# Sampling weights of a deformable convolution made by line and spread by products

**Profiler page.** How to read it: one execution, slowest core, us unless ns; L and a number is a source line. 1 busy time by engine, 2 the same in 40 slices (tenths; PEclk the granted TensorE clock), 3 DMA queues, 4 the chain that set the end, 5 groups by cost and what they waited for, 6 DMA issues and landing times.

```text
span 448.8 us, 11527 instructions; the slowest of 8 cores (440.2 to 448.8 us)
## 1 busy us (share of the span) xinstructions
PE 382.6 (85%) x5088; PEld 207.9 (46%) x5088; DVE 269.7 (60%) x361; ACT 174.3 (39%) x242; POOL 22.4 (5%) x30
## 2 busy tenths in 40 slices
PE   0469999999999999999999997788688477787893
PEld 0344333333333333334455555553467267676683
DVE  1869977589999666661006921167674957567520
ACT  1054422432244332422311312405578765857420
POOL 2200000000000000004000000000370000000000
PEclk9989999999999999999999999999688755788887
DMA  8714300000000000067000000000321100001011
GB/s 215 223 53 144 134 1 1 0 1 2 1 1 2 0 1 1 1 184 252 0 1 1 1 1 0 2 1 2 74 49 29 31 3 3 4 4 24 7 32 43
DMA packets 13114, 17.23 MB, mean 38 GB/s; under 512 B 9610, under 2 KB 10858, under 8 KB 12040
## 3 DMA queue, kind: packets, MB, share of 16 engines
q1 hardware_dynamic: 12616, 15.25, 11.6%
q10 hardware_dynamic: 448, 1.21, 1.0%
HBM read 13.89 MB, written 1.49 MB: 34 GB/s over the span
## 4 chain that ended last, share of the span: by engine, by line
PE 74%; DVE 13%; issue 4%; DMA 3%; ACT 3%; SPq 0%; DVEq 0%; ACTq 0%
PE psum L743 38%; PE psum L789 18%; PE psum L868 4%; PE psum L1064 4%; PE psum L1135 4%; DMA x_raw<-x 3%; DVE hat L1808 3%; DVE dist L1797 2%; ACT dist L1433 2%; PE psum L886 1%; PE psum L927 1%; DVE val L512 1%; DVE own L1704 1%; DVE stats L1728 1%; PE psum L825 1%
## 5 line engine op out<-in xcount | busy, mean ns | idle before, releaser
L743 PE MATMUL psum<-outer_terms,u 64*64 64x512 f32 x768 | 89.4, 608 | 0.0
L743 PE MATMUL psum<-v_terms,u 64*64 64x512 f32 x768 | 86.9, 597 | 2.6 <-issue 2.6
L743 PEld LDWEIGHTS psum<-v_terms,u 64*64 64x64 f32 x768 | 30.3, 135 | 56.2 <-issue 56.2
L743 PEld LDWEIGHTS psum<-outer_terms,u 64*64 64x64 f32 x768 | 29.9, 131 | 56.2 <-issue 56.2
L1433 ACT ACTIVATE dist<-psum 128x1024 f32<-128x1024 f32 x36 | 36.3, 1029 | 13.2 <-PE psum L998 13.2
L1797 DVE TENSOR_SCALAR dist<-dist 128x1024 f32<-128x1024 f32 x36 | 24.8, 690 | 21.5 <-ACT dist L1433 21.5
L1281 ACT ACTIVATE xm<-xm 128x2048 f32<-128x2048 f32 x8 | 15.4, 1919 | 55.9 <-DVE xm L1623 55.9
L1275 ACT ACTIVATE sm<-psum 128x1024 f32<-128x1024 f32 x16 | 18.1, 1131 | 45.2 <-PE psum L743 45.2
L1064 PE MATMUL psum<-hat,win 64*64 64x144 f32 x512 | 29.9, 354 | 6.8 <-DVE val L512 4.4
L927 PE MATMUL psum<-zeros 128*128 128x256 f32 x62 | 18.9, 464 | 18.0 <-DMA x_raw<-x 16.8
L789 PE MATMUL psum<-ht,w3s 64*64 64x512 f32 x288 | 32.9, 589 | 0.0
(11 more groups left out here) (170 smaller groups left out, 496.6 us busy)
## 6 DMA issues: line engine op xcount, KB each, us to landing
raw<-x SPq DMA_DIRECT2D x4, 1024.0 KB, 11.8
x_raw<-x SPq DMA_DIRECT2D x3, 1024.0 KB, 12.3
w3s<-w SPq DMA_DIRECT2D x1, 2304.0 KB, 10.5
x_raw<-x SPq DMA_DIRECT2D x2, 512.0 KB, 15.9
x1t<-xm SPq DMA_DIRECT2D x16, 64.0 KB, 2.1
out<-outt SPq DMA_DIRECT2D x14, 64.0 KB, 2.4
later_w4s<-w ACTq DMA_DIRECT2D x1, 864.0 KB, 5.5
offd<-offp SPq DMA_DIRECT2D x8, 54.0 KB
```

The source lines that it names most:

```text
L743: mm = pe.matmul(by_rows(to, PAIR_W), u4[half, i, v, K - 1 - j if mirrored else j, :], of[half, region, row:row + CHUNK, cols], start=star ...
```

**Old kernel.**

| | us |
|---|---|
| median of 2 executions | 463.67 (450.63 and 476.72) |
| profiled execution, its time | 450.63 |
| its span in the profile (slowest core, core 5) | 448.8 |
| spans of the 8 cores | 440.2 to 448.8 |
| PE, DVE, ACT busy over the span | 382.6, 269.7, 174.3 |
| granted PE clock, mean: cores 4 and 5 | 0.917, 0.923 |
| granted PE clock, mean: the six others | 0.958 to 0.968 |

**Reference program.**

```python
x = x + L0(gn(x))        # residual 3x3 convolutions at three scales, two deconvolutions
x = x + L1(gn(x))        # deformable 3x3 convolution, gn = group normalisation

# L1, for each image position (h, w) and tap k = (ky, kx):
offsets = conv3x3(x, w_off) + b_off              # 18 channels: dy, dx of 9 taps
py, px  = h - 1 + ky + dy,  w - 1 + kx + dx
val     = bilinear(x, py, px)                    # four neighbours, weights (1-wy)(1-wx), ...
out     = einsum("bckhw,ock->bohw", val, w_def)
```

**Patch.** Hats are made once per axis and line of the window, for all taps of a step in two parts (20 bfloat16 products, one absolute value and one DVE operation for each part): a 64-partition row of them holds both axes, three tap columns and eight lines. A unit is then eight float32 products of 256 columns with a 0/1 table, which spread the hats to the 64 window positions; ACT copies the x axis out of PSUM (128x512), and DVE multiplies it with the y axis read from PSUM. The two halves of the offset convolution stand next to each other, and the first six lots of windows are turned behind them. The order of units, groups, sums and turned windows is set by one list over all units; the far-offset count is made early, by DVE; the idle PE products between the units of the first step are gone.

```diff
-GROUPS_AT = {0: [0], 1: [1], 3: [2], 5: [3], 7: [4], 8: [5]}
-WEIGHED_AT = {6: [0, 1, 2], 7: [3, 4, 5], 8: [6, 7, 8]}
-WEIGHED_LAST = {1: [0, 1], 3: [2, 3], 5: [4, 5], 7: [6, 7], 8: [8]}
+FIRST_UNIT = [UNITS * (1 + s) for s in range(STEPS)]
+GROUPS_AFTER = {FIRST_UNIT[s] + g: (s, g) for s in range(STEPS) for g in range(GROUPS)}
+COMPACTS_AFTER = {5: 2, 8: 3, 14: 4, 17: 5, 23: 6, 26: 7}
+EARLY_COMPACTS = 2
+EDGE_HATS_AFTER, EDGES_AFTER, FAR_AFTER = 12, (16, 17), 6
+SUMS_AFTER = {FIRST_UNIT[s + 1] + at: (s, 3 * n) for s in range(STEPS - 1)
+              for n, at in enumerate((6, 7, 8) if s < STEPS - 2 else (2, 4, 5))}
...
-DIST_BANKS, TAKEN_BANKS, FAR_BANK, LAST_BANK = (0, 2), (4, 6), 6, 2
+UNIT_BANKS, TAKEN_BANKS = (0, 2), (4, 6)
 OFF_BANKS = (4, 2)
-GROUP_IN = [[TAKEN_BANKS[i] for i in order] for order in [(0, 1, 1, 1, 0, 0)] * (STEPS - 1) + [(0, 1, 0, 1, 0, 1)]]
-SUM_IN = [TAKEN_BANKS[1]] * (STEPS - 2) + [DIST_BANKS[0], DIST_BANKS[0]]
-EDGES_IN = TAKEN_BANKS[1]
+FAR_BANK = TAKEN_BANKS[0]
+TURNS_IN = [TAKEN_BANKS[1 - n % 2] for n in range(EARLY_LOTS)] + [TAKEN_BANKS[1]] * (LOTS - EARLY_LOTS)
+GROUP_IN = [[TAKEN_BANKS[g % 2] for g in range(GROUPS)]] + [[TAKEN_BANKS[1 - g % 2] for g in range(GROUPS)]] * (STEPS - 2) + [
+    [TAKEN_BANKS[1], UNIT_BANKS[0], UNIT_BANKS[1], TAKEN_BANKS[1], UNIT_BANKS[0], UNIT_BANKS[1]]]
+SUM_IN = [TAKEN_BANKS[0]] * (STEPS - 1) + [TAKEN_BANKS[1]]
+EDGES_IN, LAST_BANK = TAKEN_BANKS[0], UNIT_BANKS[0]
...
-        dist = later("dist", [P, DIST_RING, 2, BANK])
+        line_hats = later("line_hats", [P, K, 2, STRIP])
+        spread_x = later("spread_x", [P, SPREAD_RING, 2, STRIP])
...
             keep_busy(IDLE_BETWEEN)
             offset_taps(0)
-            for n in range(BEFORE_LOTS):
-                turn_windows(n)
             offset_taps(1)
-            def distances(s, n):
-                ky = n // K
-                if s == 1 and n == 0:
-                    pe.wait_ge(offs_in[1], OFFS_LOADS)
-                    pe.wait_ge(edge_abs, 1)
-                    pe.wait_ge(dist_abs, UNITS - 1)
-                elif s == 0 and n == 1:
+            def line_distances(q):
+                s, part = divmod(q, 2)
+                pe.wait_ge(offs_in[min(s, 1)], OFFS_LOADS)
+                if q >= EARLY_COMPACTS:
+                    pe.wait_ge(*place_free(place_of_compact(q)))
+                elif q == 1:
                     pe.wait_ge(off_act, HALVES)
                     pe.wait_ge(off_dve, HALVES)
-                elif s > 0 or n > 1:
-                    pe.wait_ge(dist_abs, UNITS * s + n - 1)
                 settled(pe)
                 here = 1 + 2 * s
-                runs = {0: [(1, PS - 1, here, 0), (0, 1, here + 1, PS - 1)], 1: [(0, PS, here, 0)],
-                        2: [(PS - 1, 1, here - 1, 0), (0, PS - 1, here, 1)]}[ky]
-                for axis in range(2):
+                for ky in (2,) if part else (0, 1):
+                    runs = {0: [(1, PS - 1, here, 0), (0, 1, here + 1, PS - 1)], 1: [(0, PS, here, 0)],
+                            2: [(PS - 1, 1, here - 1, 0), (0, PS - 1, here, 1)]}[ky]
                     for r0, rows, strip, row in runs:
                         for t in range(2):
                             for half in (LO, HI):
-                                at = STRIP * axis + HALF_W * row
-                                to = psum[half if t == 0 else other(half), dist_banks(s, n) + t, at:at + HALF_W * rows]
-                                mm = pe.matmul(by_rows(to, HALF_W), sels[half, 2 * n + axis, :], offs[half, r0:r0 + rows, strip + t, :],
+                                at = STRIP * t + HALF_W * row
+                                to = psum[half, unit_banks(place_of_compact(q)) + ky % 2, at:at + HALF_W * rows]
+                                mm = pe.matmul(by_rows(to, HALF_W), sels[half, ky, :], offs[half, r0:r0 + rows, strip + t, :],
                                                start=True, stop=True, skip_group_check=True)
-                mm.then_inc(dist_made, 1)
-            def edge_distances():
-                pe.wait_ge(offs_in[1], OFFS_LOADS)
-                pe.wait_ge(dist_abs, UNITS - 1)
+                if q == 3:
+                    for e, (row, strip) in enumerate(((0, 1), (PS - 1, STRIPS))):
+                        for half in (LO, HI):
+                            at = HALF_W * e
+                            to = psum[half, unit_banks(place_of_compact(q)) + 1, at:at + HALF_W]
+                            mm = pe.matmul(to, sels[half, (K - 1) * e, :], offs[half, row, strip, :], start=True, stop=True,
+                                           skip_group_check=True)
+                mm.then_inc(line_dist, 1)
+            def spread_hats(i):
+                s, n = divmod(i, UNITS)
+                ky, kx = divmod(n, K)
+                if n % (2 * K) == 0:
+                    pe.wait_ge(line_made, 2 * s + (1 if n == 0 else 2))
+                pe.wait_ge(*place_free(place_of_unit(i)))
+                settled(pe)
+                for axis in range(2):
+                    for t in range(2):
+                        for half in (LO, HI):
+                            to = psum[half if t == 0 else other(half), unit_banks(place_of_unit(i)) + t, STRIP * axis:STRIP * (axis + 1)]
+                            mm = pe.matmul(to, spreads[half, kx, axis, :], line_hats[half, ky, t, :], start=True, stop=True,
+                                           skip_group_check=True)
+                mm.then_inc(spread_made, 1)
...
-            def step(s):
-                last = s == STEPS - 1
-                if s == 0:
-                    edge_distances()
-                for n in range(UNITS):
-                    if not last:
-                        distances(s + 1, n)
-                    if (s, n) in TURNS_AT:
-                        turn_windows(TURNS_AT[s, n])
...
-            for s in range(STEPS):
-                step(s)
+            def count_far():
+                pe.wait_ge(far_sum, 1)
+                pe.wait_ge(*lot_taken(BEFORE_LOTS + 1))
+                settled(pe)
+                pe.matmul(psum[0:1, FAR_BANK, 0:1], far[:, 0:1], far[:, 1:2], start=True, stop=True).then_inc(far_total, 1)
+            for n in range(4):
+                turn_windows(n)
+            pe.wait_ge(sel_in, 16 * 5)
+            line_distances(0)
+            turn_windows(4)
+            line_distances(1)
+            turn_windows(5)
+            for i in range(ALL_UNITS + UNITS):
+                if i < ALL_UNITS:
+                    spread_hats(i)
+                if i in LOTS_AFTER:
+                    turn_windows(LOTS_AFTER[i])
+                if i in COMPACTS_AFTER:
+                    line_distances(COMPACTS_AFTER[i])
+                if i == EDGE_HATS_AFTER:
+                    spread_edge_hats()
+                if i == FAR_AFTER:
+                    count_far()
+                if i in GROUPS_AFTER:
+                    sample_group(*GROUPS_AFTER[i])
+                if i in EDGES_AFTER:
+                    sample_edges(*((0, PATCHES // 2) if i == EDGES_AFTER[0] else (PATCHES // 2, PATCHES)))
+                if i in SUMS_AFTER:
+                    s, k = SUMS_AFTER[i]
+                    for n in range(3):
+                        weigh(s, k + n)
...
-            def absolute(s, n):
-                act.wait_ge(dist_made, UNITS * s + (n + 1))
-                before = UNITS * s + n - DIST_RING
-                if before >= 0:
-                    act.wait_ge(prod_dve, before + 1)
-                if (s, n) == (1, 2):
-                    act.wait_ge(edge_hats, 1)
-                first = dist_banks(s, n)
-                act.activation(dist_at(s, n), psum[:, first:first + 2, :], ACT.Abs).then_inc(dist_abs, 1)
...
+            def absolute(q):
+                s, part = divmod(q, 2)
+                act.wait_ge(line_dist, q + 1)
+                if s > 0:
+                    act.wait_ge(spread_made, UNITS * s - (0 if part else K))
+                first = unit_banks(place_of_compact(q))
...
+                ins = act.activation(to, of, ACT.Abs)
...
+            def copy_spread(i):
+                act.wait_ge(spread_made, i + 1)
+                if i >= SPREAD_RING:
+                    act.wait_ge(prod_dve, i - SPREAD_RING + 1)
+                first = unit_banks(place_of_unit(i))
+                copy(spread_x[:, i % SPREAD_RING], psum[:, first:first + 2, STRIP:BANK]).then_inc(spread_copied, 1)
...
             own_rows()
+            take_offsets(0)
+            split_offsets(dve, 0)
+            late_rows()
+            def largest_offset(n):
+                dve.wait_ge(off_act, n + 1)
+                settled(dve)
+                dve.tensor_reduce(excess[:, n:n + 1], off32[:, n], AX.X, ALU.max, apply_absolute_value=True).then_inc(excess_done, 1)
+            largest_offset(0)
+            take_offsets(1)
+            split_offsets(dve, 1)
             gaps(0)
             dve.memset(hat_e[:], 0.0).then_inc(edge_step_dve, 1)
```

(101 more changed lines are left out.)

250 lines of the change are left out of this document (129 added, 121 removed).

**Outcome.** Faster: a run takes 1.9% less time than it did.

Over runs taken side by side the ratio of the time after to the time before is 0.9808, with a 95% interval of 0.976 to 0.9856: about 8.6 us less of 449; the interval lies on both sides of 0.98, so it stays open whether the gain is over 2%. The profiled execution took 440.85 us (450.63 before). In the profile the slowest core is now core 0, with a span of 439.1 us; before it was core 5 with 448.8.

What follows compares the result with a forecast made beforehand. The last stage was taken as the bound: DVE in its first units, no full engine in its four steps. Terms +3, -1, -1 and -3 gave -2 us in all: 448.5 us, range 438 to 461.

Steps and rivals of the forecast that it cites:

- The two middle steps: Last stage, two steps with units: nine units add 6.3 us of PE work, each step 1 to 2 us longer: +3.
- A unit of spread products was put at 1.0 us: PE, spread products: 0.3 us a unit before, 1.0 after; 0.7 us more in 36 units, 25 us of PE work.
- 5.5 in 22.05 us: Last stage, a step from 402.34 to 424.39: of its 22.05 us about 5.5 are idle PE.
- 20 and 6 were put: DVE and ACT work: DVE loses some 20 us, ACT some 6.
- The last step was given nothing: Last stage, the step without units: the forecast's sum has no term for it.
- The first step, -3: Last stage, first step: ran after a stretch at clock 0.74 with PE idle; a busier PE should keep 0.81: -3.
- The first units and the offset convolution, -2: Ahead of the steps: -1 from the first nine units, -1 from the earlier second offset half.
- not 3: Offset convolution: the earlier second half gives 3 us; windows turned behind it and line hats take back 2.
- A unit was put at 1.3 us: First nine units: 1.37 us of DVE work a unit give way to a PE, ACT, DVE loop of about 1.3 us.
- The slowest core: First step of the last stage: the forecast took the profiled core's clock, 0.81, as kept after the change.

**Why the prediction was wrong.**

A gain of 2 us was forecast, 448.5 us; measured were 440.85 us and a ratio of 0.9808, four times the forecast gain. The main cause of the measured outcome is the relief of both DVE (no hat operation of 128x1024 in each unit) and ACT (a copy of 512 columns instead of an absolute value of 1024). Put into the old kernel alone, with PE left as it was, the two reliefs cut the last stage, from the first product of the offset convolution to the end, from 120.3 to 109.0 us on cores at full clock. In three steps of the old kernel PE waited 15.9 us for DVE and ACT, 13.8 of it for copies of samples and windows out of PSUM, which stand in the same queues as the work of the units; with the reliefs alone it waited 8.9, in the new kernel 0.4. The float32 spread products on PE gave 7.2 us of that back (114.5 against 107.3 us with the same products in bfloat16), and the new order and the rest are left with 1.7 us, which is within the spread between cores. With an operation of the old length put back on DVE the new kernel's stage grew by 12.1 us, with ACT's full copy put back by 6.5. The first of these holds DVE between ACT's copy and the product that frees PE's banks; in the old kernel the hat operation came after ACT had freed the banks, and cutting it alone gave 4.5 us.

- **The two middle steps were to become 1 to 2 us longer each, limited by PE: +3.** This step failed. They became 0.4 and 1.4 us shorter. Two terms of the sum were off. A unit of spread products was put at 1.0 us, 0.7 more than before, from rows of a core at clock 0.81; on most cores the stage ran at 1.00, and there it takes 0.87. The rate itself was well read (only that sixteen such instructions, at 1.80 us for 24, are 1.2 us and not 1.1): from the start of 24 of them to the start of what follows it is 1.57 us on the core at 0.81 (418.92 to 420.49), 1.05 for sixteen, and on core 0 of the old kernel, at 1.00, 1.30 or 0.87:

```profile
415.04 1.52 PE L1135 MATMUL psum<-val,wdefs 64*64 64x256 f32 x24
416.34 0.45 PE L998 MATMUL psum<-offs,sels 64*64 64x64 bf16 x16
```

  Nine units then add about 5.1 us and not 6.3, which fits into the idle time (PE of core 0 of the old kernel waited 15.9 us for DVE and ACT in three steps, 5.3 us a step; the forecast had 5.5 in 22.05 us, a stretch that begins 1.34 us ahead of the step's first sample). The second term is what would be left of the waits. By its own figures the forecast had 6.3 less 5.5, or 0.8 us more a step, and put it at 1 to 2; after the change 0.4 us of such waits are left in three steps. DVE lost 15.2 us of busy time and ACT 10.5, where 20 and 6 were put. PE is now the nearest limit (busy 10.00 of 10 us at 410 us; with bfloat16 products the third step is 2.5 us shorter), but not the only one: DVE's load put back makes the same step 1.7 us longer, ACT's 0.9.
- **The last step was given nothing.** It makes no units, and the time from its first sample to the end still fell from 22.1 to 20.8 us. The reliefs did not do that: with both in the old order it took 21.9 us, and in all five kernels with the new order 20.6 to 21.1, whatever their loads. So it goes with the rest of the change, most likely the order and banks of that step, which no run took apart.
- **The first step, -3, from a busier PE that keeps its clock.** The size was right, 21.8 to 18.3 us, and the clock did change, from means of 0.59 to 0.84 to 1.00. It is not shown that the clock is the cause, so the size may be luck. With PE kept busy ahead of the step alone the step took 24.2 us and the clock fell inside it; with bfloat16 spread products it took 17.7 us at 0.66 to 0.88. The old order with both reliefs and little PE work had it at 19.4, at a mean clock of 0.68 to 0.77. From these runs I would put most of it down to the waits and call the clock of 1.0 their result, but no run held the clock alone. The Trainium skill, TensorE: Matmul & The Clock Gate, section What's actually happening, says that PE starts throttled and that activity releases the throttle; by that rule the trace agrees, with 0.59 over 350 to 360 us, in which PE of the old kernel stood idle for 5.2 us, and 1.00 over the same stretch of the new one, where its longest pause was 1.05 us.
- **The first units and the offset convolution, -2.** They gave nothing, 36.1 us before and 36.2 after. The convolution ended 5.6 us earlier (12.4 against 18.0 us), not 3, and the turned windows, line hats and units behind it took all of that back (23.8 against 18.1). With four lots of windows between the halves again the stretch is 36.1 us, so their adjacency gave nothing. A unit was put at 1.3 us; in core 0 the nine took 16.6 us, 1.8 each with the windows and line hats between them. They gained by the reliefs (18.1 to 13.5 us in the old order) and lost it again, 3.6 us of it to the float32 products (23.8 against 20.2 with bfloat16 ones).
- **The slowest core.** The profile that the prediction used is that of a core at 0.81, and the forecast assumed that this stays. In the old kernel such pairs of cores took about 5 us longer in the stage, and after the change the profiled execution has none: the span of the slowest core fell by 9.7 us, the stage on a core at full clock by 5.8. In one series of runs 11 of 40 pairs of cores of the old kernel at their usual span had a mean clock near 0.92; in its own runs the new kernel had 1 of 34. An execution of the old kernel without such a pair took 447.12 us, so about 3 of the 8.6 us are this. It does not go with these loads: the old order with both reliefs had 5 of 18 such pairs, the new kernel with DVE's load back 0 of 33, with ACT's back 0 of 18, with bfloat16 products 0 of 19. What else in the change keeps it away was not tried.

In the stages at full clock the sum is thus 0 for the stretch ahead of the steps, -3.5, -0.4, -1.4 and -1.3 for the steps, against -2, -3, +3 and 0. These are differences of medians by part and add up to 6.6, where the medians of the whole stage differ by 5.8. So of the forecast's miss of some 7 us about 3 are the slowest core and the rest is the steps.

**What to carry to other kernels.**

Where three engines hand PSUM banks around, none may be full, and the busy share of each says little: price a relief by what waits behind it in its engine's queue and in the loop (PE, then ACT, then DVE), not by whether its engine has idle time. The same 0.69 us a unit on DVE was worth 4.5 us in the old kernel and 12.1 where it held the banks. Work moved onto a PE that waits for the others can fit into its waits if the others are made lighter in the same change, as here. And before summing, look at the granted clock of all cores in the stage that matters: the profiled core may be at a clock that the others do not have, and both the cost of new PE work and the room for it change with it.

**What the runs showed of the hardware.**

- With each short bfloat16 product issued three times and the hat operation cut, PE showed pauses of issue between groups of up to 1.0 us, 5.0 us in three steps; the kernel with 16 float32 instructions a unit had 0.9 us of them. That the number of instructions is the cause was not tried alone.
- ACT's copy of 128x512 from PSUM took 598 ns against 1025 for 128x1024; DVE's product took 692 ns with one operand in PSUM and 686 with both in SBUF. Reading the y hats from PSUM cost DVE nothing.
- Ahead of the offset convolution the new kernel has three idle PE products instead of five, which the diff shown leaves out. With both halves in a row its 192 instructions took 12.4 us, where in the old kernel two runs of 96 at clock 1.00 took 5.4 each; in core 0 of the new kernel the granted clock was 0.50 at 320 us and 0.63 at 325.
